# A new opening for a fused subject-layer and gated-memory kernel: first weight in two halves, other input layouts and tables, a moved table load

## What was changed

Host side: x is stored tile by tile and block by block (a block of 128 channels by 512 positions is contiguous), and four small input tensors become one table. Device side: the first x block is issued on ScalarE's queue behind that table; the first subject-weight slice is loaded as two halves, right one first; its high part is written in three pieces (columns 256 to 511, 128 to 255, 0 to 127), and only the last waits for the identity to be added. TensorE takes the output blocks in the order 2, 3, 1, 0. VectorE splits the first x block before it adds the identity. There are 12 warm-ups instead of 14, on a tile of zeros that VectorE sets. The exponentials and the Gelu table load stand behind the n1 weight's copy, and two soma weight slices rather than one are split after the y of tile 0.

```diff
-WARM_UPS = 14
+WARM_UPS = 12
@@ SyncE
-            load_x0(0)
             sp.wait_ge(ids_in, 16)
-            sid = [sp.value_load(idt[0:1, 0:1], min_val=0, max_val=w_subj.shape[0] - 1)]
+            sid = [sp.value_load(idt[0:1, 0:1])]
...
-            for k in range(KT):
+            w0_rows = w_subj[bass.ds(sid[0], 1), 0].rearrange("s p e -> p (s e)")
+            sp.dma_start(stage[0][:, 2 * P:], w0_rows[:, 2 * P:]).then_inc(w0_right, 16)
+            sp.dma_start(stage[0][:, :2 * P], w0_rows[:, :2 * P]).then_inc(stage_in[0], 16)
+            for k in range(1, KT):
+                sp.dma_start(xraw[:, k], x_t[0, k]).then_inc(x0_in[k], 16)
                 load_weight(k)
-                if k + 1 < KT:
-                    load_x0(k + 1)
@@ TensorE, first_subject_layer
                 for k in range(KT - 1):
-                    pe.wait_ge(w_hi, AT_L0 + k + 1)
                     pe.wait_ge(xl, k + 1)
-                    for o in range(KT):
+                    if k == 0:
+                        pe.wait_ge(w0_part, 1)
+                    for o in (2, 3, 1, 0):
+                        if k == 0 and o == 1:
+                            pe.wait_ge(w0_part, 2)
+                        if o == (2 if k else 0):
+                            pe.wait_ge(w_hi, AT_L0 + k + 1)
...
-            pe.wait_ge(ident_done, 1)
+            pe.wait_ge(warm_zero, 1)
             for _ in range(WARM_UPS):
-                pe.matmul(psA[:, 0, 0:P], ident[:], ident[:], start=True, stop=True)
+                pe.matmul(psA[:, 0, 0:P], w2wide[:], w2wide[:], start=True, stop=True)
@@ ScalarE
             act.dma_start(vec[:], vecs).then_inc(small_in, 16)
-            act.dma_start(sca[:], scal.partition_broadcast(P)).then_inc(small_in, 16)
-            act.dma_start(w2raw[:], w_n2).then_inc(small_in, 16)
-            act.dma_start(bn2[:], bn_2).then_inc(small_in, 16)
+            act.dma_start(xraw[:, 0], x_t[0, 0]).then_inc(x0_in[0], 16)
...
             high_x0(0)
+            act.wait_ge(w0_right, 16)
+            act.activation(wl0[:, 0, HI, 2 * P:], stage[0][:, 2 * P:], ACT.Copy).then_inc(w0_part, 1)
+            act.wait_ge(stage_in[0], 16)
+            act.activation(wl0[:, 0, HI, P:2 * P], stage[0][:, P:2 * P], ACT.Copy).then_inc(w0_part, 1)
             for k in range(KT):
-                split_weight(k)
+                if k == 0:
+                    act.wait_ge(diag_done, 1)
+                    act.activation(wl0[:, 0, HI, 0:P], stage[0][:, 0:P], ACT.Copy).then_inc(w_hi, 1)
+                else:
+                    split_weight(k)
                 if k + 1 < KT:
                     high_x0(k + 1)
-                if k == KT - 2:
-                    act.wait_ge(exp_ready, 1)
-                    act.activation(exps[:], sca[:], ACT.Exp).then_inc(exp_done, 1)
-                    act.activation(bexp[:], bexp[:], ACT.Exp).then_inc(exp_done, 1)
-
-                    act.activation(unused[:], sca[:, 0:1], ACT.Gelu)
-            for i in range(AT_N1, AT_SOMA + 3):
+            split_weight(AT_N1)
+            act.wait_ge(exp_ready, 1)
+            act.activation(exps[:], vec[:, V_SCAL:V_SCAL + S_COLS], ACT.Exp).then_inc(exp_done, 1)
+            act.activation(bexp[:], bexp[:], ACT.Exp).then_inc(exp_done, 1)
+
+            act.activation(unused[:], vec[:, V_SCAL:V_SCAL + 1], ACT.Gelu)
+            for i in range(AT_SOMA, AT_SOMA + 2):
                 split_weight(i)
             act.wait_ge(bsubj_in, 16 * BATCH)
             high_y0()
-            split_weight(AT_SOMA + 3)
+            for i in range(AT_SOMA + 2, AT_SOMA + 4):
+                split_weight(i)
@@ VectorE
+            dve.memset(w2wide[:], 0.0).then_inc(warm_zero, 1)
             dve.wait_ge(ident_done, 1)
             for k in range(KT):
+                if k == 0:
+                    x_low(0, (k,))
                 dve.wait_ge(stage_in[k], 16)
                 add_identity(stage[k], k)
-                x_low(0, (k,))
+                if k == 0:
+                    dve.wait_ge(w0_right, 16)
+                if k > 0:
+                    x_low(0, (k,))
                 split_weight(k)
...
-            for i in range(AT_N1, AT_SOMA + 3):
+            for i in range(AT_N1, AT_SOMA + 2):
                 split_weight(i)
             dve.wait_ge(bsubj_in, 16 * BATCH)
             low_y0()
-            split_weight(AT_SOMA + 3)
+            for i in range(AT_SOMA + 2, AT_SOMA + 4):
+                split_weight(i)
@@ host
-        "x_t": np.ascontiguousarray(tiled(x, 2).reshape(TILES, N, KT, P).transpose(0, 3, 2, 1)),
+        "x_t": np.ascontiguousarray(tiled(x, 2).reshape(TILES, N, KT, P).transpose(0, 2, 3, 1)),
```

More of the change, by code:

```diff
@@ L56, with build @@
 V_BETA = V_BLEND + 8
-V_COLS = 25
 S_COLS = 1 + D
-def build(nc, x_t, ids, w_subj, b_subj, w_g, w_n1, w_n2, w_soma, w_temp, w_out, vecs, scal, bn_2, gamma, beta, out):
+V_SCAL = V_BETA + 4
+V_WN2 = V_SCAL + S_COLS
+V_BN2 = V_WN2 + D
+V_COLS = V_BN2 + 1
+def build(nc, x_t, ids, w_subj, b_subj, w_g, w_n1, w_soma, w_temp, w_out, vecs, gamma, beta, out):
     mod_dram = nc.dram_tensor("mod_rows", (D * N,), F32).ap()
@@ L105, in build @@
         bsubj = sb("bsubj", [P, BATCH, KT])
-        w2raw = sb("w2raw", [P, D])
         w2wide = sb("w2wide", [P, P])
         unused = sb("unused", [P, 1])
-        sca = sb("sca", [P, S_COLS])
-        bn2 = sb("bn2", [D, 1])
         half_bn2 = sb("half_bn2", [D, 1])
@@ L141, in build @@
         diag_done = sem("diag_done")
+        warm_zero = sem("warm_zero")
+        w0_part = sem("w0_part")
+        w0_right = sem("w0_right")
         w_hi, w_lo = sem("w_hi"), sem("w_lo")
@@ L216, in _ @@
             sp.dma_start(idt[:], ids).then_inc(ids_in, 16)
-            def load_x0(c):
-                sp.dma_start(xraw[:, c], x_t[0, :, c]).then_inc(x0_in[c], 16)
-            load_x0(0)
             sp.wait_ge(ids_in, 16)
-            sid = [sp.value_load(idt[0:1, 0:1], min_val=0, max_val=w_subj.shape[0] - 1)]
+            sid = [sp.value_load(idt[0:1, 0:1])]
             def load_weight(i):
@@ L244, in _ @@
             sp.wait_ge(xl, KT)
-            sp.dma_start(xraw[:], x_t[1]).then_inc(x_in, 16)
+            sp.dma_start(xraw[:], x_t[1].rearrange("k p t -> p k t")).then_inc(x_in, 16)
             for i in range(AT_TEMP, AT_OUT):
@@ L253, in load_x @@
                 sp.wait_ge(xl, n * KT)
-                sp.dma_start(xraw[:], x_t[bass.ds(n, 1)].rearrange("a p k t -> p (a k) t")).then_inc(x_in, 16)
+                sp.dma_start(xraw[:], x_t[bass.ds(n, 1)].rearrange("a k p t -> p (a k) t")).then_inc(x_in, 16)
             def store(n, rows=KT):
@@ L920, in small_constants @@
                 dve.memset(ctx_last[:], 0.0)
-                dve.memset(w2wide[:], 0.0)
                 link(dve.memset(tr_last[:], 0.0))
-                dve.wait_ge(small_in, 16 * 4)
+                dve.wait_ge(small_in, 16)
                 bl = [vec[:, V_BLEND + d * KT:V_BLEND + (d + 1) * KT] for d in range(D)]
@@ L928, in small_constants @@
                 m.then_inc(exp_ready, 1)
-                dve.tensor_scalar(half_bn2[:], bn2[:], 0.5, None, ALU.mult)
+                dve.tensor_scalar(half_bn2[:], vec[0:D, V_BN2:V_BN2 + 1], 0.5, None, ALU.mult)
                 dve.tensor_scalar(half_b[:], vec[:, 0:V_BN1], 0.5, None, ALU.mult).then_inc(setup, 1)
             def decays_and_blend():
-                link(dve.tensor_copy(w2wide[:, 0:D], w2raw[:]))
+                link(dve.tensor_copy(w2wide[:, 0:D], vec[:, V_WN2:V_WN2 + D]))
                 dve.tensor_copy(wn2[:, 1], w2wide[:])
@@ L1265 @@
     subj = tiled(tiled(L0_cond_weight, 1), 2)
+    scal = np.concatenate([np.asarray(L1_cond_tau_ctx).reshape(1), np.asarray(condB_tauraws)])
+    bn_2 = np.zeros((P, 1), np.float32)
+    bn_2[0:D, 0] = np.asarray(condB_bn2)
     arrays = {
-        "x_t": np.ascontiguousarray(tiled(x, 2).reshape(TILES, N, KT, P).transpose(0, 3, 2, 1)),
+        "x_t": np.ascontiguousarray(tiled(x, 2).reshape(TILES, N, KT, P).transpose(0, 2, 3, 1)),
         "ids": np.asarray(itok_B_0_7).reshape(1, BATCH),
@@ L1272 @@
         "w_n1": np.ascontiguousarray(rows(L1_cond_Wn1).transpose(1, 0, 2).reshape(1, P, E)),
-        "w_n2": np.ascontiguousarray(np.asarray(cond_256).T),
         "w_soma": rows(tiled(L1_cond_Wsoma, 0)),
@@ L1278 @@
             [chan(L1_cond_bg), chan(L1_cond_bsoma), chan(L1_cond_btemp), np.asarray(L1_cond_bn1).reshape(P, 1),
-             *[chan(row) for row in np.asarray(cond_1024)], chan(L1_cond_beta)], axis=1)),
-        "scal": np.concatenate([np.asarray(L1_cond_tau_ctx).reshape(1), np.asarray(condB_tauraws)]),
-        "bn_2": np.asarray(condB_bn2).reshape(D, 1),
+             *[chan(row) for row in np.asarray(cond_1024)], chan(L1_cond_beta),
+             np.broadcast_to(scal, (P, S_COLS)), np.asarray(cond_256).T, bn_2], axis=1)),
         "gamma": np.asarray(L1_cond_gamma),
```

## The computation

```python
x = x + einsum('bnh,boh->bno', x, weight[ids]) + bias[ids]      # 512 -> 512, weight chosen by subject
ctx = causal_ema(x, tau_ctx)
gated = x * sigmoid(concat(x, ctx) @ Wg.T + bg)                 # Wg: 512 x 1024
h1 = gelu(x @ Wn1.T + bn1)                                      # 512 -> 128
mod = 0.5 + sigmoid(h1 @ Wn2.T + bn2)                           # 2 values a position
traces = [causal_ema(gated * mod[..., d], tau[d]) for d in range(2)]
temporal = sum over d of traces[d] * softmax(blend)[d]
gate = sigmoid(temporal @ Wtemp.T + btemp)
soma = gelu(x @ Wsoma.T + bsoma)
out = x + layernorm((soma * gate) @ Wout.T) * gamma + beta
```

## The kernel as it stood

| | |
|---|---|
| median of 3 runs | 563.39 us (563.34 to 563.53) |
| profiled execution: its time / its span | 563.32 us / 561.2 us |
| PE (TensorE) busy | 554.1 us, 99% of the span |
| DVE (VectorE) busy | 490.3 us, 87% |
| ACT (ScalarE) busy | 220.8 us, 39% |
| POOL (GpSimd) busy | 76.7 us, 14% |
| mean granted TensorE clock | 0.998 |

### One profiled run, no edit

The page is one execution under the profiler, slowest core; times in us unless marked ns, Lnnn a source line. Parts: engine busy times, 40 slices in busy tenths (PEclk is TensorE's granted clock), DMA queues, the critical chain, the costliest instruction groups (busy, mean ns, idle before and its releaser), DMA issues.

```text
span 561.2 us, 7029 instructions
## 1 busy us (share of the span) xinstructions
PE 554.1 (99%) x2444; PEld 458.3 (82%) x2444; DVE 490.3 (87%) x746; ACT 220.8 (39%) x366; POOL 76.7 (14%) x100
## 2 busy tenths in 40 slices
PE   8999999999999999999999999999999999999996
PEld 7788888888788888888888888888888888888884
DVE  4899999798898988889898997979979799799967
ACT  5981644323633144341454216341172422633240
POOL 0000014100150004200042000520005100061002
PEclk9999999999999999999999999999999999999999
DMA  7743120413004300143002230031400311005102
GB/s 242 257 128 107 37 76 0 134 21 111 0 20 132 85 27 0 75 150 77 36 1 75 77 112 1 0 114 37 112 0 0 114 37 39 0 1 150 39 0 75
DMA packets 30094, 37.86 MB, mean 67 GB/s; under 512 B 3046, under 2 KB 19686, under 8 KB 29174
## 3 DMA queue, kind: packets, MB, share of 16 engines
q1 hardware_dynamic: 29490, 37.40, 22.2%
q10 hardware_dynamic: 580, 0.15, 0.1%
HBM read 20.73 MB, written 8.42 MB: 52 GB/s over the span
## 4 chain that ended last, share of the span: by engine, by line
PE 83%; DVE 8%; issue 4%; ACT 3%; DMA 1%; POOL 0%; SPq 0%; DVEq 0%; POOLq 0%; ACTq 0%
PE psA L318 12%; PE psA L320 12%; PE psA L319 12%; PE psB L318 11%; PE psB L320 11%; PE psB L319 11%; PE psA L489 4%; PE psA L490 4%; PE psA L493 4%; DVE tr L985 2%; DVE cts L907 1%; PE psA L570 1%; ACT ys L625 1%; DVE tr L1043 1%; ACT y L624 1%
## 5 line engine op out<-in xcount | busy, mean ns | idle before, releaser
L871 POOL TENSOR_TENSOR res<-res,beta_b 128x512 f32<-128x512 f32 x28 | 51.3, 1863 | 386.7 <-DVE xs_sgs L907 386.7
L1043 DVE TENSOR_TENSOR_SCAN tr<-decay,tr_last,tr 128x512 f32<-128x512 f32 x64 | 78.5, 1268 | 0.0
L684 ACT ACTIVATE cts<-tr 128x512 fp32r<-128x512 f32 x32 | 20.3, 635 | 98.7 <-DVE tr L1050 98.5
L907 DVE TENSOR_TENSOR cts<-tr,cts 128x512 fp32r<-128x512 f32 x64 | 50.7, 793 | 5.8 <-ACT cts L684 5.8
L985 DVE TENSOR_TENSOR_SCAN tr<-decay,ctx_last,y 128x512 f32<-128x512 f32 x32 | 53.4, 1710 | 0.0
L707 ACT ACTIVATE th<-psA,half_b 128x512 f32<-128x512 f32 x24 | 16.5, 689 | 80.8 <-PE psA L320 80.8
L904 DVE SCALAR_TENSOR_TENSOR tr<-th,blend,mod 128x512 f32<-128x512 f32 x64 | 45.3, 749 | 1.1
L318 PE MATMUL psB<-xs_sgs,wl 128*128 128x512 f32 x116 | 45.3, 390 | 0.0
L320 PE MATMUL psB<-xs_sgs,wl 128*128 128x512 f32 x116 | 45.1, 389 | 0.0
L319 PE MATMUL psB<-xs_sgs,wl 128*128 128x512 f32 x116 | 45.1, 389 | 0.0
L489 PE MATMUL psA<-wout,xs_sgs 128*128 128x512 f32 x112 | 43.7, 390 | 0.1
(11 more groups left out here) (183 smaller groups left out, 1253.2 us busy)
## 6 DMA issues: line engine op xcount, KB each, us to landing
res<-normed SPq DMA_DIRECT2D x64, 128.0 KB, 2.7
out<-res SPq DMA_DIRECT2D x31, 256.0 KB, 2.0
xraw<-in_x_t SPq DMA_DIRECT2D x7, 1024.0 KB, 5.0
mod<-mod_rows SPq DMA_DIRECT2D x8, 512.0 KB, 3.7
xraw<-in_x_t SPq DMA_DIRECT2D x4, 256.0 KB, 5.0
res<-in_w_subj SPq DMA_DIRECT2D x4, 256.0 KB, 5.1
res<-in_w_g SPq DMA_DIRECT2D x4, 256.0 KB, 3.7
res<-in_w_temp SPq DMA_DIRECT2D x4, 256.0 KB, 3.1
```

The source lines that it names most:

```text
L684: act.activation(cts[:, tr_slot(c), HI], tr0[:, c % 2], ACT.Copy).then_inc(bl_hi, 1)
L871: pool.tensor_tensor(res[:, j], res[:, j], beta_b[:], ALU.add).then_inc(res_beta, 1)
L907: return dve.tensor_tensor(dst, a, bits(hi), ALU.subtract)
L1043: dve.tensor_tensor_scan(buf, decay[:, 1 + d:2 + d].to_broadcast([P, N]), buf, tr_last[:, d, c:c + 1], ALU.mult, ALU.add).then_inc(trace, 1)
```

## Forecast, written ahead of the run

TensorE was taken to set the time; three idle places in the opening summed to 1.5 us, about half expected, since the table load is only moved on a full ScalarE: 562.6 us, 8 in 10 between 561.8 and 563.3.

## On the chip

About level: a run takes 0.22% less time than it did.

The changed kernel takes 562.34 us (median of 13, 561.68 to 562.90), the kernel before, run beside it, 563.39 us (563.14 to 563.84): ratio 0.9978, 95% interval 0.9971 to 0.9985. The medians are 1.05 us apart; the ratio says 0.22%, some 1.2 us, with an interval from 0.15% to 0.29%.

The account below looks back on a forecast made before the run.

Parts of the forecast that it names:

- the sum: Three idle places of TensorE in the opening, 1.5 us in full; about half was expected as gain.
- no later: Condition on the first x block: landing no later on the other queue, for the 0.5 to 0.6 us gain to hold.
- The start of the first real matmul: Opening: from 6.81 to 6.3 us, a gain of 0.5 to 0.6 us, low part of first x block as last condition.
- cost nothing: The 12 warm-ups before the first real matmul take at most 4.6 us, start earlier, end near 5.5 us and cost nothing.
- The wait of 0.44 us at k = 3: TensorE waits because the 1.28 us table load stands ahead of that slice's copy; this wait goes away.
- The 0.52 us ahead of n1: TensorE idles there since VectorE starts the low parts of y only at 17.59 us; n1 expected 0.5 to 1.0 us earlier.
- Microseconds saved in the opening should reach the end: TensorE, busy 419.88 of 420.00 us in the steady part, sets the time, so what the opening saves shortens the whole.
- The clock worry: TensorE idle before the first matmul runs first blocks at slower clock: near 564.6 us; slower by over 0.2% had chance 0.05.

## Afterwards

### Why the prediction was right in its time, and where its steps missed

It said 562.6 us (561.8 to 563.3), with a change of under 0.2% the likeliest; 562.34 us was measured, 0.22% faster by the ratio. The time fits, but partly by luck. A gain that the sum did not contain, from the layout of x, came in for terms that brought nothing.

**The main cause of the gain is the new layout of x, and it was not a term of the sum.** The sum gave the layout of x no worth (the first block was only to land "no later") and let the split weight and the moved table load bring the gain. The runs show otherwise: with the old layout put back into the changed kernel the time is 563.51 us (ratio 0.9996), so all the rest together is worth nothing that can be measured without it; with the new layout as the only change the time is 562.87 us (ratio 0.9989), half of the whole gain. Before, the 2 KB pieces of a block lay 8 KB apart, and the first block took 3.8 us from issue to landing; block by block it takes 2.7 us. With the pieces 12 KB apart it takes 3.0 us, and the kernel 562.63 us. The later slices gain as well: the weight for k = 3 is copied at 11.42 us, and at 13.28 us with the old layout put back.

**The start of the first real matmul: its direction was right, its size and its last condition not.** Forecast was a gain of 0.5 to 0.6 us, with the low part of the first block as the last condition. Measured were 1.39 us (6.89 to 5.50), since the block came 1.12 us earlier (its copy starts at 3.85, not 4.97 us). The low part was ready at 5.28 us and the right half of the weight at 5.33 us. The warm-ups held the first real weight load until 5.47 us, so they did not quite cost nothing, as forecast, but about 0.1 us. With the layout alone the first real matmul did not come earlier at all (6.95 us): the first weight, which lands whole and gets its identity before it is copied, was ready at 6.68 us, and 14 warm-ups ran until 6.92 us. That run won its time behind the first matmul, with n1 at 17.97 instead of 18.48 us. What the halves are worth by themselves was not tried.

**The wait of 0.44 us at k = 3 went away, and it was worth nothing.** The prediction counted it, since the Gelu table load stands ahead of that slice's copy. In the changed kernel with the table load put back, the wait is there again with 0.73 us, and the time is 562.38 us. In the kernel before with the load moved and nothing else but the order of one soma slice, the time is 563.75 us against 563.59 (ratio 1.0004, 0.9995 to 1.0013). With the new layout alone the wait was gone although the load stayed in its place. The prediction named the reason, that the load only moves ahead of the y copies on a full ScalarE, and discounted the sum for it; the right discount for this term was all of it. In its old place the load filled time in which ScalarE would otherwise have waited for the slice for k = 3 (in the new place such waits of 0.40 to 0.44 us show in the profiles).

**The 0.52 us ahead of n1 stayed, for another reason** (0.50 us). The prediction blamed VectorE, which starts the low part of y at 17.59 us, and half counted on the time. In the changed kernel VectorE starts it at 16.04 us, but now the table load on ScalarE holds both engines up. It starts at 12.78 us, ahead of two soma copies and the y copies, which start at 15.23 us; VectorE waits 1.46 us for the first soma copy, splits two soma slices, and only then comes to y. With the table load put back the y copies wait for TensorE (0.28 us), and n1 starts without an idle time ahead of it, at 17.54 us, but behind the 0.73 us at k = 3. One wait was changed for another.

**"Microseconds saved in the opening should reach the end" failed in part.** 1.54 us were saved ahead of n1 and 1.2 us of span remained. A TensorE at 419.88 of 420.00 us seemed to be the only chain, but a second one ends at nearly the same time. It runs over VectorE, whose first gate weight split moved by 0.93 us only, from 22.46 to 21.53 us, and then over the transfers that bring the modulation of the second tile. TensorE, further ahead, waits for ScalarE's soma result at 94 us (0.16 us, new), and behind these transfers for the gated soma at 146 us (0.80 us instead of 0.54). By the starts of the matmuls the second wait costs 0.64 us, and cost 0.38 us before, so 0.26 of the 0.34 us that were lost (1.54 less 1.20) lie there. From the landing of the second tile's modulation to that wait's end it is 36.4 us in both, and from there 413.6 us to the end. All of this is of one profiled execution each, and the transfers ahead of the landing varied between 6.29 and 7.48 us. How much the second chain costs in the median stays open: the run that left 2.49 us of VectorE's work out to test it did not shorten the chain, since VectorE then waited 2.04 us for the first tile's modulation, and its median stayed at 562.48 us.

**The clock worry did not come true.** Feared was an idle TensorE ahead of the first matmul and first blocks at the slower of the clock's two levels. The first real matmul stands directly behind the warm-ups, at 5.50 us, and the real matmuls run 0.23 us apart from the start. The granted clock is given as 1.00 in every stretch of the opening; the warm-ups themselves, though, start 0.21 us apart up to about 4.8 us and 0.11 us apart from there on, at twice the pace.

### What to carry to other kernels

When data arrive one slice at a time, look at the layout in memory before the order of the issues: a block with an unlucky distance between its pieces can delay all that is issued with it. Before a wait on the busiest engine is removed, ask what its helpers were doing in that time and whether the helper's work after it moves too; if not, the wait comes back further on. An engine at 99% does not exclude a second chain at the same length: compare how far a landmark on each engine moved, not only the first one. And before a run that takes work off a chain is read as a test of it, look whether the chain became shorter: here the engine waited for a transfer instead.

### What the runs showed of the hardware

- The distance between pieces matters at 8 KB. Block 0 of x, 128 pieces of 2 KB, took from issue to landing 3.8 and 4.0 us on SyncE's queue and 3.6 us on ScalarE's with 8 KB between the starts of the pieces, 3.0 us with 12 KB, and 2.7 to 2.8 us as one contiguous block (four profiles). The Trainium skill, "DMA: Bandwidth & Descriptors", section "Latency and other measured facts", tells of HBM row pitches of 2 MiB and more at which copies slow down (164 GB/s at 2 MiB and 103 at 4 MiB, against 207 at 512 KiB), and that 4 KiB of padding on the pitch of 4 MiB restored the full rate. These runs show the same cure at a pitch of 8 KB, for a single transfer of 256 KB. Why it helps was not tried.
- The queue made no difference to the first block in the new layout: 2.8 us from SyncE's queue (new layout as the only change), 2.7 us from ScalarE's (the changed kernel). The Trainium skill, "DMA: Bandwidth & Descriptors", section "Issuing engines are not separate DMA queues", says that transfers share the 16 DMA engines whoever starts them; the runs agree for this block.
- Matmuls of 128x512 run at full pace (0.23 us from one to the next) from the first real one on, 5.5 us into the span, after warm-ups whose operands are all zeros. The warm-ups start 0.21 us apart at first and 0.11 us apart later; in six of the eight profiles the step lies between 4.4 and 6.4 us after the start of the span, with zeros as with the identity as operands. Where it came late, as with the new layout as the only change (6.4 us), the warm-ups ended late too.
- A wait shown on a weight load costs a little less than its length. At the wait near 146 us in the changed kernel 0.80 us on the weight load were 0.64 us by the starts of the matmuls, and 0.54 us were 0.38 us before. The busy time lost in the stretch (0.38 and 0.12 us) is smaller still, since the rows of neighbouring matmuls overlap (0.39 us long, 0.23 us apart).
